# Two-layer recurrence: the second layer's state update moves from VectorE to ScalarE, and its chunk work is spread one step wider

## The chip, the cores and the metric

The kernel runs as one launch on the 8 cores of one Trainium2 chip. Each core takes one of 8 sequences through the whole network; the cores exchange nothing. The metric is the device time of the slowest core in microseconds (us). Besides TensorE, VectorE (DVE), ScalarE (ACT), GpSimd (POOL) and the DMA queues of SyncE (SP), each of which takes its own instructions in order, there is no other clockwork: engines wait for one another on semaphores only.

## The reference

A sequence has 512 steps of 128 features. Three parts come one after the other, with layer norms: a memory filter (`_L0_attn`), six layers of local attention with gated feed-forward (`_L0_ffn`), and a part with a recurrence of two layers (`_L1_attn`) that ends in a mixture of 8 experts (`_L1_ffn`). The change lies in the recurrence:

```python
def lru_layer(x, Wi, Wif, Whf, bhf, h0):
    ni = jnp.tanh(jnp.einsum('btd,hd->bth', x, Wi))
    fi = jnp.einsum('btd,hd->bth', x, Wif)
    ...
    def step(h, inp):
        ni_t, fi_t = inp
        g = jax.nn.sigmoid(h @ Whf.T + bhf + fi_t)
        h_next = h + g * (jnp.tanh(ni_t) - h)
        return (h_next, h_next)
...
for i in range(2):
    h = lru_layer(h, lWi[i], lWif[i], lWhf[i], lbhf[i], l_init_hidden[i])
```

Each step needs the h of the step before it, in a product with `Whf`, a sigmoid and a mix; the second layer reads the first layer's h.

## The kernel before

Features lie on the 128 partitions, steps along the free axis. `stage_recurrence` holds the recurrence and what follows it; each engine has a block of its own, and in each a loop over `s` writes out step after step by hand. At `s` the first layer (n = 0) does its step s and the second layer (n = 1) its step s - LAG (`cells(s)`), with LAG = CH + 5 = 21. The second layer gets its input in chunks of CH = 16 steps.

The state is not h but v, h less tanh(tanh(.)) of the step's input (`tn`). With k = 1 - g = sigmoid(-a) a step is v(t+1) = k(t) v(t) + d(t), where d, `step_to`, is the difference of neighbouring columns of `tn`, made ahead for a whole chunk (`change`). In the names of the rows below:

- **product**, TensorE: four 32-column matrix products (eight instructions in the trace) that add `scaled_w` times k(t-1) to column t of `a0even`/`a0odd` (first layer) or `a1even`/`a1odd` (second). The columns already hold bias, `Wif` times the input and `Whf` times `tn`. It waits for k(t-1) and `scaled_w` of step t-1.
- **sigmoid**, ScalarE (L1694): k(t) into `factor`, straight from that column.
- **scan**, VectorE (L1834): reads two columns of `factor` and of `state`, writes v(t+1) into `state`. It waits until `kept_scaled[n]` is 2(t+1): sigmoid t and scaling t both count it up.
- **scaling**, VectorE (L1788, `scale_weights`): `scaled_w(t)` = `Whf` with v(t) on its rows. It waits for v(t), `v_done[n]`. The product that uses it is that of t+1.

VectorE's order in a step is scan 0, scan 1, scaling 0, scaling 1. At the last step of a chunk VectorE adds v and `tn` to h of the first layer (L1843). In the next chunk's first four steps TensorE makes the second layer's input (`ni1`, which waits for h), the `Wif` part, the bias and the `Whf` part, in places AT_INPUT, AT_FORGET, AT_BIAS, AT_HIDDEN = 0 to 3; ScalarE makes the two tanh, and VectorE the differences (L1798, AT_CHANGE = 3). `beside` puts entry work of the sequence's next quarter (norms and gate inputs of 128 steps, "units") between the steps; it leaves out the four AT steps.

ScalarE elsewhere has activations with scale and bias read from memory, one value per partition; the closest to the new one is the normalisation at L865:

```python
act.activation(xn[:, :], z[:, :], ACT.Identity, scale=vec[:, g, 2 * FCH:2 * FCH + 1],
```

Of the kernel before, what the change touches and what calls it, by code (L numbers as in the profile page):

```python
# [8 lines left out]
ALU = mybir.AluOpType  # L9
# [5 lines left out]
P = 128  # L15
# [1260 lines left out]
def stage_recurrence(nc, ins, keep):  # L1276
    CH = 16
    NCH = SEQ // CH
    LAG = CH + 5
    COLS = 32  # L1280
    UNITS = SEQ // P
    HALF = SEQ // 2
# [2 lines left out]
    EPS = 1e-5  # L1285
    HI, LO = 0, 1

    AT_INPUT, AT_FORGET, AT_BIAS, AT_HIDDEN = 0, 1, 2, 3
    AT_TANH, AT_TANH_TANH, AT_CHANGE, AT_H = 1, 2, 3, CH - 1

    (TOTAL, DEVIATION, SQUARE, COPY, VARIANCE, FLOOR, DIAG, SPREAD, SCALE, SQUARE_X, RMS, RMS_FLOOR_AT, RMS_DIAG, RMS_SPREAD, NORMED,
     CANDIDATE, TANH, TANH_TANH) = 0, 2, 4, 5, 6, 8, 11, 13, 15, 17, 19, 21, 24, 26, 28, 30, 32, 33
# [10 lines left out]
    with ExitStack() as ctx:  # L1303
# [173 lines left out]
        def _(pe):  # L1477
# [137 lines left out]
            for s in range(SEQ + LAG):  # L1615
                for n, t in cells(s):

                    if t:
                        pe.wait_ge(kept_scaled[n], 2 * t)
                        product(column(n, t), scaled_w[n][:, (t - 1) % 2, :], kept_part[n][:, t - 1:t], False, True).then_inc(a_ps[n], 1)  # L1620
                r = making(s, AT_INPUT)
                if r is not None:

                    pe.wait_ge(h_made, r + 1)
                    steps = slice(r * CH, (r + 1) * CH)
                    product(ni1[:, steps], w[:, W_I[1], :], h0[:, steps], True, True).then_inc(ni1_in, 1)
                r = making(s, AT_FORGET)
                if r is not None:
                    product(a1[r % 2][:, 0:CH], w[:, W_IF[1], :], h0[:, r * CH:(r + 1) * CH], True, False)
                r = making(s, AT_BIAS)  # L1630
                if r is not None:
                    product(a1[r % 2][:, 0:CH], bias[:, 1, :], ones[:, 0:CH], False, False)
# [38 lines left out]
        @block.scalar  # L1671
        def _(act):
            def early(u, k):
                if k == SQUARE:
                    entry.act_square(act, u)
                if k == COPY:
                    entry.act_copy(act, u)
                if k == SQUARE_X:
                    entry.act_square_x(act, u)
                if k == TANH and u > 1:  # L1680
                    entry.act_tanh(act, u)
                if k == TANH_TANH and u > 1:
                    entry.act_tanh_tanh(act, u)

            act.activation(shg[:, 0, 0, 0:1], ones[:, 0:1], ACT.Sigmoid)

            for s in range(SEQ + LAG):
                for n, t in cells(s):

                    if t:  # L1690
                        act.wait_ge(a_ps[n], t)
                    else:
                        act.wait_ge(a_in[n], 1)
                    act.activation(factor[n][:, 1, t:t + 1], column(n, t), ACT.Sigmoid, scale=-1.0).then_inc(kept_scaled[n], 1)  # L1694
                r = making(s, AT_TANH)
                if r is not None:
                    act.wait_ge(ni1_in, r + 1)
                    act.activation(ni[:, :], ni1[:, r * CH:(r + 1) * CH], ACT.Tanh).then_inc(ni1_done, 1)
                r = making(s, AT_TANH_TANH)
                if r is not None:  # L1700
                    act.wait_ge(ni1_done, r + 1)
                    act.activation(tn[:, 1, r * CH + 1:(r + 1) * CH + 1], ni[:, :], ACT.Tanh).then_inc(tn1_done, 1)
                beside(s, early)

            for b in range(2):
                act.wait_ge(cell_ps, 2 * b + 1)
                act.activation(half(na, b), cell_bank[b][:, 0:HALF], ACT.Tanh).then_inc(tanh_made, 1)
                act.wait_ge(tanh_made, 2 * b + 1)
                act.activation(half(tt, b), half(na, b), ACT.Tanh).then_inc(tanh_made, 1)
                act.wait_ge(cell_ps, 2 * b + 2)  # L1710
                act.activation(half(ga, b), gate_bank[b][:, 0:HALF], ACT.Sigmoid, bias=vec[:, 3:4]).then_inc(ga_done, 1)
            for b in range(2):
                act.wait_ge(dev2_in, b + 1)
                act.activation(half(sq2, b), work_bank[b][:, 0:HALF], ACT.Square).then_inc(squared2, 1)
            for b in range(2):
                act.activation(half(yc2, b), work_bank[b][:, 0:HALF], ACT.Copy).then_inc(copied2, 1)
            for b in range(2):
                act.wait_ge(logit_ps, b + 1)
                act.activation(logit[:, 2 * b:2 * b + 2, :], cell_bank[b][:, 0:2 * E].rearrange("p (k e) -> p k e", e=E), ACT.Copy).then_inc(logit_done, 1)
            act.wait_ge(routed, 2)  # L1720
            act.activation(low[:, :, :], score[:, :, :], ACT.Sigmoid).then_inc(logit_done, 1)
            act.activation(high[:, :, :], score[:, :, :], ACT.Sigmoid, scale=-1.0).then_inc(logit_done, 1)
            for b in range(2):
                act.wait_ge(sh_ps, 2 * b + 1)
                act.activation(shg[:, b, :, :], gate_bank[b][:, :].rearrange("p (i t) -> p i t", i=2), ACT.Sigmoid).then_inc(sg_sh_done, 1)
            act.wait_ge(turned_ps, 1)
            act.activation(gates[:, :], cell_bank[0][:, :], ACT.Copy).then_inc(gates_in, 1)

            def rounded(n):
                act.wait_ge(xs_done, n + 1)  # L1730
# [53 lines left out]
        def _(dve):  # L1784
# [36 lines left out]
            dve.wait_ge(zeroed, 3)  # L1821
            begin(0)
            for s in range(SEQ + LAG):
                for n, t in cells(s):

                    dve.wait_ge(kept_scaled[n], 2 * (t + 1))
                    size = P if n == 0 else CH
                    if t % size == 0:

                        dve.wait_ge(delta[n], t // size + 1)  # L1830
                    if t % size == size - 1:

                        dve.wait_ge(delta[n], min(t // size + 2, SEQ // size))
                    dve.tensor_tensor_scan(state[n][:, BEFORE:TO, t + 1], factor[n][:, :, t], state[n][:, V:TO + 1, t], 0.0,  # L1834
                                           ALU.mult, ALU.add).then_inc(v_done[n], 1)
                for n, t in cells(s):
                    if t + 1 < SEQ:
                        scale_weights(n, t + 1)
                if s % CH == AT_H and s < SEQ:

                    r = s // CH
                    dve.wait_ge(v_done[0], (r + 1) * CH + 1)
                    dve.tensor_tensor(h0[:, r * CH:(r + 1) * CH], v[0][:, r * CH + 1:(r + 1) * CH + 1],  # L1843
                                      tn[:, 0, r * CH + 2:(r + 1) * CH + 2], ALU.add).then_inc(h_made, 1)
                r = making(s, AT_CHANGE)
                if r is not None:
                    dve.wait_ge(tn1_done, r + 1)
                    change(1, max(r * CH - 1, 0), SEQ if (r + 1) * CH == SEQ else (r + 1) * CH - 1).then_inc(delta[1], 1)
                    if r == 0:
                        begin(1)  # L1850
# [283 lines left out]
```

## Time and profile before

| | |
|---|---|
| median of 3 runs | 999.22 us (994.64 to 999.77) |
| profiled execution | 1005.22 us, span of its slowest core 1003.4 us |
| spans of the 8 cores | 983.3 to 1003.4 us |
| first sigmoid of the recurrence | 606.3 us from the start of the span |
| work behind the recurrence begins | 943.8 us |
| busy over the span | PE 84%, DVE 84%, ACT 66%, POOL 48% |

The recurrence takes a third of the time. All times of rows are from the start of the span, on the slowest core, core 3. The stages before and behind the recurrence are the same program in both kernels.

### The profile page before, as it was taken

Reading aid. Unit: us, or ns where it says so; the run is one execution under the profiler, and the core shown is the slowest. Engines: PE = TensorE matmul, PEld = TensorE weight load, DVE = VectorE, ACT = ScalarE, POOL = GpSimd, SP = SyncE. Lnnn points to the kernel's source line nnn. Section 1 sums busy time; section 2 is a strip of 40 time slices with the busy share of each in tenths; the row PEclk is TensorE's granted clock in tenths of the full one; section 3 lists DMA queues with packets and bytes.
Section 4 is the critical chain, followed back from the end, with each engine's and each line's share of the span. In section 5 each row is a group of like instructions: output and inputs, shape, how many; then the busy total and the mean of one; then the engine's idle time right before and its main releaser. Section 6 shows DMA issues by size and latency. Waiting matters only on the chain. (4 is left out here: it accounts for less than half of the span.)

```text
span 1003.4 us, 37604 instructions; the slowest of 8 cores (983.3 to 1003.4 us)
## 1 busy us (share of the span) xinstructions
PE 839.0 (84%) x14714; PEld 667.7 (67%) x14714; DVE 843.5 (84%) x3314; ACT 661.7 (66%) x2474; POOL 476.9 (48%) x480
## 2 busy tenths in 40 slices
PE   7356989998997999999999876888788777777686
PEld 3234768877785887788778765666666666666453
DVE  7276888897897889789989637999999999999775
ACT  1125888997996999799889853554554555555333
POOL 0279979987996988899889510000000000000102
PEclk9668999999998999999999985555555555555689
DMA  4213020311303032030221001000000000000000
GB/s 115 69 22 74 12 62 12 86 50 25 75 12 62 12 85 58 16 76 11 65 60 30 12 2 30 5 4 4 5 4 4 4 4 5 4 4 5 1 1 10
DMA packets 16544, 30.07 MB, mean 30 GB/s; under 512 B 4056, under 2 KB 7408, under 8 KB 16368
## 3 DMA queue, kind: packets, MB, share of 16 engines
q1 hardware_dynamic: 16368, 27.68, 11.3%
q8 instruction: 116, 1.90, 0.8%
q14 instruction: 60, 0.49, 0.2%
HBM read 21.12 MB, written 0.26 MB: 21 GB/s over the span
## 5 line engine op out<-in xcount | busy, mean ns | idle before, releaser
L1788 DVE TENSOR_SCALAR sb_rec_scaled_w<-sb_keep_lru_w,sb_rec_state 128x128 f32<-128x128 f32 x1024 | 247.0, 282 | 1.6
L821 ACT ACTIVATE sb_lay_prob<-ps_lay_bankS,sb_lay_nmax,sb_lay_rn 128x128 f32<-128x128 f32 x384 | 172.0, 476 | 5.4 <-DVE sb_lay_nmax L1127 5.0
L564 PE MATMUL ps_lay_bankA<-sb_keep_wqkv,sb_lay_xs 128*128 128x512 f32 x432 | 143.1, 443 | 27.9 <-DVE sb_keep_wqkv L1038 14.4
L954 POOL TENSOR_TENSOR sb_lay_rn<-sb_lay_floor,sb_keep_power 128x8 f32<-128x8 f32 x96 | 160.5, 1672 | 4.2
L1834 DVE TENSOR_TENSOR_SCAN sb_rec_state<-sb_rec_factor,sb_rec_state 128x2 f32<-128x2 f32 x1024 | 144.3, 161 | 13.6 <-ACT sb_rec_factor L1694 5.7
L962 POOL TENSOR_TENSOR sb_lay_rot<-sb_lay_rot,sb_lay_rotb 128x512 f32<-128x512 f32 x96 | 125.9, 1322 | 0.4 <-DVE sb_lay_rotb L1084 0.4
L564 PEld LDWEIGHTS ps_lay_bankA<-sb_keep_wqkv,sb_lay_xs 128*128 128x128 f32 x432 | 74.7, 200 | 42.1 <-issue 14.7
L1481 PE MATMUL ps_keep_a0even<-sb_rec_factor,sb_rec_scaled_w 128*32 128x1 f32 x2040 | 72.9, 202 | 29.1 <-ACT sb_rec_factor L1694 6.9
L1481 PE MATMUL ps_keep_a0odd<-sb_rec_factor,sb_rec_scaled_w 128*32 128x1 f32 x2048 | 73.1, 202 | 26.3 <-DVE sb_rec_scaled_w L1788 4.9
L1694 ACT ACTIVATE sb_rec_factor<-ps_keep_a0even 128x1 f32<-128x1 f32 x256 | 44.2, 173 | 75.1 <-PE ps_keep_a0even L1481 74.8
L1694 ACT ACTIVATE sb_rec_factor<-ps_keep_a0odd 128x1 f32<-128x1 f32 x256 | 44.2, 173 | 71.1 <-PE ps_keep_a0odd L1481 71.0
L1481 PEld LDWEIGHTS ps_keep_a0even<-sb_rec_factor,sb_rec_scaled_w 128*32 128x32 f32 x2040 | 51.9, 142 | 51.9 <-DVE sb_rec_scaled_w L1788 30.9
L821 ACT ACTIVATION_READ_ACCUMULATOR sb_lay_prob<-ps_lay_bankS,sb_lay_nmax,sb_lay_rn 128x1 f32 x384 | 85.3, 222 | 0.0
L1764 POOL TENSOR_TENSOR sb_rec_base<-sb_keep_x,sb_keep_xn 128x256 f32<-128x256 f32 x2 | 1.7, 838 | 175.2 <-DVE sb_rec_state L1834 175.2
L1481 PEld LDWEIGHTS ps_keep_a0odd<-sb_rec_factor,sb_rec_scaled_w 128*32 128x32 f32 x2048 | 52.1, 142 | 48.6 <-DVE sb_rec_scaled_w L1788 33.4
L176 POOL TENSOR_TENSOR sb_rec_in_rstd<-sb_rec_in_var,sb_keep_power 128x1 f32<-128x1 f32 x4 | 2.2, 545 | 160.3 <-DVE sb_rec_in_var L172 160.3
L1481 PE MATMUL ps_rec_a1odd<-sb_rec_factor,sb_rec_scaled_w 128*32 128x1 f32 x2048 | 72.3, 200 | 4.7 <-ACT sb_rec_factor L1694 4.4
L785 ACT ACTIVATE sb_lay_sq<-ps_lay_bankA 128x512 f32<-128x512 f32 x96 | 60.3, 629 | 22.8 <-PE ps_lay_bankA L564 22.8
L1078 DVE TENSOR_TENSOR sb_lay_rot<-ps_lay_bankA,sb_lay_tab 128x512 f32<-128x512 f32 x96 | 65.5, 682 | 11.0 <-ACT sb_lay_sq L785 5.4
L1481 PE MATMUL ps_rec_a1even<-sb_rec_factor,sb_rec_scaled_w 128*32 128x1 f32 x2040 | 72.2, 201 | 0.8 <-ACT sb_rec_factor L1694 0.5
L1084 DVE TENSOR_TENSOR sb_lay_rotb<-ps_lay_bankA,sb_lay_tab 128x256 f32<-128x256 f32 x192 | 71.5, 413 | 1.0 <-POOL sb_lay_rot L962 1.0
L1109 DVE TENSOR_REDUCE sb_lay_ss<-sb_lay_sq 128x8 f32<-128x512 f32 x96 | 64.8, 676 | 0.1
(351 smaller groups left out, 2195.5 us busy)
## 6 DMA issues: line engine op xcount, KB each, us to landing
sb_keep_wraw<-att_wqkv SPq DMA_DIRECT2D x36, 256.0 KB, 5.7
sb_lay_vmix<-sb_lay_vtok SPq DMA_DIRECT2D x48, 128.0 KB, 2.3
sb_lay_wo<-att_wo SPq DMA_DIRECT2D x6, 512.0 KB, 4.5
sb_lay_w<-ffn_w SPq DMA_DIRECT2D x6, 384.0 KB, 4.9
sb_keep_wraw<-moe_w SPq DMA_DIRECT2D x6, 256.0 KB, 5.4
sb_lay_w<-ffn_w SPq DMA_DIRECT2D x6, 192.0 KB, 5.2
sb_lay_scale<-att_scale SPq DMA_DIRECT2D x6, 128.0 KB, 6.0
sb_keep_lru_w<-lru_w SPq DMA_DIRECT2D x1, 576.0 KB, 6.4
```

The costliest lines, as they stand in the source:

```text
L564: last = pe.matmul(bank[:, :], xs[a][:, i % 2, :], wqkv[c][:, j, :], start=(n == 0), stop=(n == 2))
L785: act.activation(sq[:, j % 2, :], bankA[j % 2][:, :], ACT.Square).then_inc(sq_done, 1)
L821: last = act.activation(prob[:, place, :], bankS[:, q % 2, k * P:(k + 1) * P], ACT.Exp, bias=nmax[:, place:place + 1], scale=rn[:, i % 2, ...
L954: pool.tensor_tensor(rn[:, i % 2, j, :], floor[:, i % 2, j, :], keep["power"][:, 0:1].broadcast_to([P, HB]), ALU.pow).then_inc(rn_done, 1)
L962: pool.tensor_tensor(rot[:, i % 2, j, :], rot[:, i % 2, j, :], rotb[:, j % 2, :], ALU.add).then_inc(added, 1)
L1078: dve.tensor_tensor(rot[:, i % 2, j, :].rearrange("p (h e) -> p h e", e=DH), part, cos, ALU.mult).then_inc(rot_cos, 1)
L1084: last = dve.tensor_tensor(rotb[:, j % 2, :].rearrange("p (h e) -> p h e", e=DH)[:, :, a:a + H2], part[:, :, c:c + H2], sin, ALU.mult)
L1109: dve.tensor_reduce(ss[:, i % 2, j, :], sq[:, j % 2, :].rearrange("p (h e) -> p h e", e=DH), AX.X, ALU.add).then_inc(ss_done, 1)
L1481: last = pe.matmul(out[m:m + COLS, :], weights[:, m:m + COLS], src, start=start, stop=stop, skip_group_check=True)
L1694: act.activation(factor[n][:, 1, t:t + 1], column(n, t), ACT.Sigmoid, scale=-1.0).then_inc(kept_scaled[n], 1)
L1788: dve.tensor_scalar(scaled_w[n][:, t % 2, :], w[:, W_HF[n], :], v[n][:, t:t + 1], None, ALU.mult).then_inc(kept_scaled[n], 1)
L1834: dve.tensor_tensor_scan(state[n][:, BEFORE:TO, t + 1], factor[n][:, :, t], state[n][:, V:TO + 1, t], 0.0, ALU.mult, ALU.add).then_inc(v_d ...
```

## The change

The second layer's scan is taken off VectorE. ScalarE moves v on in its place, with one activation of one column (`advance`), Identity with scale k(t) and bias d(t) from memory, right behind the second layer's sigmoid of the same step. It keeps the scan's waits: `kept_scaled[1]` at 2(t+1), and `delta[1]` at a chunk's ends. VectorE's order in a step becomes scaling 1, scan 0, scaling 0. LAG is 22. The chunk's products come in the order bias, input, `Wif` part, nothing, `Whf` part (steps 0, 1, 2, 4), the two tanh and the differences one step later each, and the differences stand between scan and scaling of the first layer.

```diff
-    LAG = CH + 5
+    LAG = CH + 6
...
-    AT_INPUT, AT_FORGET, AT_BIAS, AT_HIDDEN = 0, 1, 2, 3
-    AT_TANH, AT_TANH_TANH, AT_CHANGE, AT_H = 1, 2, 3, CH - 1
+    AT_BIAS, AT_INPUT, AT_FORGET, AT_HIDDEN = 0, 1, 2, 4
+    AT_TANH, AT_TANH_TANH, AT_CHANGE, AT_H = 2, 3, 4, CH - 1
...
+            def advance(t):
+
+                act.wait_ge(kept_scaled[1], 2 * (t + 1))
+                if t % CH == 0:
+
+                    act.wait_ge(delta[1], t // CH + 1)
+                if t % CH == CH - 1:
+
+                    act.wait_ge(delta[1], min(t // CH + 2, SEQ // CH))
+                act.activation(v[1][:, t + 1:t + 2], v[1][:, t:t + 1], ACT.Identity, scale=kept_part[1][:, t:t + 1],
+                               bias=step_to[1][:, t:t + 1]).then_inc(v_done[1], 1)
+
...
+                if 0 <= s - LAG < SEQ:
+                    advance(s - LAG)
...
-                for n, t in cells(s):
-
-                    dve.wait_ge(kept_scaled[n], 2 * (t + 1))
...
-                    dve.tensor_tensor_scan(state[n][:, BEFORE:TO, t + 1], factor[n][:, :, t], state[n][:, V:TO + 1, t], 0.0,
-                                           ALU.mult, ALU.add).then_inc(v_done[n], 1)
-                for n, t in cells(s):
-                    if t + 1 < SEQ:
-                        scale_weights(n, t + 1)
+                if 0 < s - LAG < SEQ:
+                    scale_weights(1, s - LAG)
+                if s < SEQ:
+                    dve.wait_ge(kept_scaled[0], 2 * (s + 1))
...
+                    dve.tensor_tensor_scan(state[0][:, BEFORE:TO, s + 1], factor[0][:, :, s], state[0][:, V:TO + 1, s], 0.0,
+                                           ALU.mult, ALU.add).then_inc(v_done[0], 1)
+                r = making(s, AT_CHANGE)
+                if r is not None:
+                    dve.wait_ge(tn1_done, r + 1)
+                    change(1, max(r * CH - 1, 0), SEQ if (r + 1) * CH == SEQ else (r + 1) * CH - 1).then_inc(delta[1], 1)
+                if s + 1 < SEQ:
+                    scale_weights(0, s + 1)
```

The order in which ScalarE takes its instructions, first as before, where a chunk begins (steps 0 and 1 of a chunk; `a0` is the first layer's sigmoid, `a1` the second's, L1698 and L1702 the two tanh):

```order
L1694 ACTIVATE sb_rec_factor<-ps_keep_a0even 128x1
L1694 ACTIVATE sb_rec_factor<-ps_rec_a1even 128x1
L1698 ACTIVATE sb_rec_ni<-ps_rec_ni 128x16
L1694 ACTIVATE sb_rec_factor<-ps_keep_a0even 128x1
L1694 ACTIVATE sb_rec_factor<-ps_rec_a1even 128x1
L1702 ACTIVATE sb_keep_tn<-sb_rec_ni 128x16
```

And in the changed kernel, where the sigmoid has become L1706, the two tanh L1712 and L1716, and L1694 is the advance (steps 2 and 3 of a chunk):

```order
L1706 ACTIVATE sb_rec_factor<-ps_keep_a0even 128x1
L1706 ACTIVATE sb_rec_factor<-ps_rec_a1even 128x1
L1694 ACTIVATE sb_rec_state<-sb_rec_state,sb_rec_factor 128x1
L1712 ACTIVATE sb_rec_ni<-ps_rec_ni 128x16
L1706 ACTIVATE sb_rec_factor<-ps_keep_a0even 128x1
L1706 ACTIVATE sb_rec_factor<-ps_rec_a1even 128x1
L1694 ACTIVATE sb_rec_state<-sb_rec_state,sb_rec_factor 128x1
L1716 ACTIVATE sb_keep_tn<-sb_rec_ni 128x16
```

A third ScalarE instruction stands in each step between the second layer's sigmoid and the next one of the first layer.

VectorE before, around the chunk's differences (L1798); the scan is named SCALAR_TENSOR_TENSOR here and TENSOR_TENSOR_SCAN in the trace:

```order
L1834 SCALAR_TENSOR_TENSOR sb_rec_state<-sb_rec_factor,sb_rec_state 128x2 x2
L1788 TENSOR_SCALAR sb_rec_scaled_w<-sb_keep_lru_w,sb_rec_state 128x128 x2
L1798 TENSOR_TENSOR sb_rec_state<-sb_keep_tn 128x16
L1834 SCALAR_TENSOR_TENSOR sb_rec_state<-sb_rec_factor,sb_rec_state 128x2 x2
L1788 TENSOR_SCALAR sb_rec_scaled_w<-sb_keep_lru_w,sb_rec_state 128x128 x2
```

The same place of the changed kernel (scan L1848, scaling L1802, differences L1812):

```order
L1848 SCALAR_TENSOR_TENSOR sb_rec_state<-sb_rec_factor,sb_rec_state 128x2
L1812 TENSOR_TENSOR sb_rec_state<-sb_keep_tn 128x16
L1802 TENSOR_SCALAR sb_rec_scaled_w<-sb_keep_lru_w,sb_rec_state 128x128 x2
L1848 SCALAR_TENSOR_TENSOR sb_rec_state<-sb_rec_factor,sb_rec_state 128x2
L1802 TENSOR_SCALAR sb_rec_scaled_w<-sb_keep_lru_w,sb_rec_state 128x128 x2
```

One scan is gone from each step, the pair of scalings is now the first layer's of one step and the second layer's of the next, and the differences stand between a scan and the scaling that needs it.

## Rows read from the trace of the kernel before

**Rows 1.** The page: its head, and the chain that ended last by engine and line.

```profile
span 1003.4 us, 37604 instructions; the slowest of 8 cores (983.3 to 1003.4 us)
...
DVE 27%; PE 8%; ACT 2%; issue 2%; POOL 0%; DVEq 0%; POOLq 0%; ACTq 0%
DVE sb_rec_scaled_w L1788 16%; DVE sb_rec_state L1834 9%; ACT sb_rec_factor L1694 1%; PE ps_keep_a0even L1481 1%; PE ps_rec_ni L1481 1%; PE ps_rec_a1odd L1481 1%; PE ps_keep_a0odd L1481 1%; DVE sb_rec_xpart L1951 0%; ACT sb_rec_sg L1740 0%; DVE sb_rec_state L1798 0%; PE ps_rec_norm L184 0%; DVE sb_rec_h L1843 0%; DVE sb_rec_xs L1945 0%; PE ps_rec_ni L1584 0%; PE ps_rec_norm L167 0%
```

**Rows 2.** Busy time by stretch: length, engines' busy us (instructions), granted clock, DMA.

```profile
core 3: us, PE busy (x) PEld busy (x) DVE busy (x) ACT busy (x) POOL busy (x), PEclk, DMA share, GB/s
...
619.70:930.80 311.10, 249.32 (x8836) 203.59 (x8836) 302.65 (x2037) 167.54 (x1050) 2.18 (x4) 0.50 0.02 4
```

**Rows 3.** Timeline of VectorE, both layers: start, length, instruction, count, idle before.

```profile
806.86 0.28 DVE L1834 TENSOR_TENSOR_SCAN sb_rec_state<-sb_rec_factor,sb_rec_state 128x2 f32<-128x2 f32 x2
807.06 0.47 DVE L1788 TENSOR_SCALAR sb_rec_scaled_w<-sb_keep_lru_w,sb_rec_state 128x128 f32<-128x128 f32 x2
807.45 0.28 DVE L1834 TENSOR_TENSOR_SCAN sb_rec_state<-sb_rec_factor,sb_rec_state 128x2 f32<-128x2 f32 x2
```

**Rows 4.** Timeline of all engines with the first layer alone.

```profile
611.65 0.17 ACT L1694 ACTIVATE sb_rec_factor<-ps_keep_a0even 128x1 f32<-128x1 f32 x1 [0.41 <-PE ps_keep_a0even L1481]
611.86 0.16 DVE L1834 TENSOR_TENSOR_SCAN sb_rec_state<-sb_rec_factor,sb_rec_state 128x2 f32<-128x2 f32 x1
611.88 0.29 PE L1481 MATMUL ps_keep_a0even<-sb_rec_factor,sb_rec_scaled_w 128*32 128x1 f32 x8 [0.29 <-ACT sb_rec_factor L1694]
612.05 0.28 DVE L1788 TENSOR_SCALAR sb_rec_scaled_w<-sb_keep_lru_w,sb_rec_state 128x128 f32<-128x128 f32 x1
612.23 0.17 ACT L1694 ACTIVATE sb_rec_factor<-ps_keep_a0even 128x1 f32<-128x1 f32 x1 [0.41 <-PE ps_keep_a0even L1481]
```

**Rows 5.** Timeline of all engines where a chunk of 16 steps begins.

```profile
802.55 0.17 ACT L1694 ACTIVATE sb_rec_factor<-ps_keep_a0even 128x1 f32<-128x1 f32 x1 [0.22 <-PE ps_keep_a0even L1481]
...
802.85 0.17 DVE L1843 TENSOR_TENSOR sb_rec_h<-sb_rec_state,sb_keep_tn 128x16 f32<-128x16 f32 x1
...
803.07 0.31 PE L1481 MATMUL ps_rec_ni<-sb_rec_h,sb_keep_lru_w 128*32 128x16 f32 x8 [0.38 <-DVE sb_rec_h L1843]
...
803.54 0.17 ACT L1694 ACTIVATE sb_rec_factor<-ps_keep_a0even 128x1 f32<-128x1 f32 x1 [0.61 <-PE ps_keep_a0even L1481]
803.64 0.17 ACT L1694 ACTIVATE sb_rec_factor<-ps_rec_a1odd 128x1 f32<-128x1 f32 x1
...
805.52 0.17 DVE L1798 TENSOR_TENSOR sb_rec_state<-sb_keep_tn 128x16 f32<-128x16 f32 x1
...
812.46 0.17 ACT L1694 ACTIVATE sb_rec_factor<-ps_keep_a0even 128x1 f32<-128x1 f32 x1 [0.22 <-PE ps_keep_a0even L1481]
```

**Rows 6.** Groups by line and shape: count, busy us, mean ns of one, idle before.

```profile
L1788 DVE TENSOR_SCALAR sb_rec_scaled_w<-sb_keep_lru_w,sb_rec_state 128x128 f32<-128x128 f32 x1024 | 247.0, 282 | 1.6
...
L1685 ACT ACTIVATE sb_rec_shg<-sb_keep_ones 128x1 f32<-128x1 f32 x1 | 0.2, 203 | 0.0
```

**Rows 7.** Single lines, L865 and L193: duration in ns, least, median, most.

```profile
L865 ACT ACTIVATE sb_lay_xn<-sb_lay_z,sb_lay_vec x24: 496/550/561, 122.7 to 598.3; 128x128 f32<-128x128 f32 x24
...
L193 ACT ACTIVATE sb_lay_in_sq<-sb_keep_x x2: 298/334/369, 571.8 to 586.9; 128x128 f32<-128x128 f32 x2
L193 ACT ACTIVATE sb_rec_in_sq<-sb_keep_x x2: 303/304/304, 681.2 to 764.4; 128x128 f32<-128x128 f32 x2
```

**Rows 8.** Timeline of all engines around one L865 that had waited.

```profile
320.99 0.28 DVE L1183 TENSOR_TENSOR sb_lay_z<-sb_lay_yc,ps_lay_bankW 128x128 f32<-128x128 f32 x1
...
321.31 0.50 ACT L865 ACTIVATE sb_lay_xn<-sb_lay_z,sb_lay_vec 128x128 f32<-128x128 f32 x1 [4.38 <-DVE sb_lay_z L1183]
...
321.71 0.58 ACT L832 ACTIVATE sb_lay_oT<-ps_lay_bankO 128x512 f32<-128x512 f32 x1
```

**Rows 9.** The second layer's sigmoid, L1694, and VectorE behind the recurrence.

```profile
L1694 ACT ACTIVATE sb_rec_factor<-ps_rec_a1even x256: 168/173/174, 619.8 to 934.1; 128x1 f32<-128x1 f32 x128
...
943.79 1.29 DVE L1856 TENSOR_TENSOR sb_rec_hid<-sb_rec_state,sb_keep_tn 128x256 f32<-128x256 f32 x2
```

More of the change, by code:

```diff
@@ L1620, in _ @@
                         product(column(n, t), scaled_w[n][:, (t - 1) % 2, :], kept_part[n][:, t - 1:t], False, True).then_inc(a_ps[n], 1)
+                r = making(s, AT_BIAS)
+                if r is not None:
+                    product(a1[r % 2][:, 0:CH], bias[:, 1, :], ones[:, 0:CH], True, False)
                 r = making(s, AT_INPUT)
@@ L1628, in _ @@
                 if r is not None:
[L1629 to L1632, printed above, removed]
+                    product(a1[r % 2][:, 0:CH], w[:, W_IF[1], :], h0[:, r * CH:(r + 1) * CH], False, False)
                 r = making(s, AT_HIDDEN)
@@ L1823, in _ @@
             for s in range(SEQ + LAG):
-                for n, t in cells(s):
-                    dve.wait_ge(kept_scaled[n], 2 * (t + 1))
[L1827 to L1833, printed above, removed]
-                    dve.tensor_tensor_scan(state[n][:, BEFORE:TO, t + 1], factor[n][:, :, t], state[n][:, V:TO + 1, t], 0.0,
-                                           ALU.mult, ALU.add).then_inc(v_done[n], 1)
-                for n, t in cells(s):
-                    if t + 1 < SEQ:
-                        scale_weights(n, t + 1)
+                if 0 < s - LAG < SEQ:
+                    scale_weights(1, s - LAG)
+                if s < SEQ:
+                    dve.wait_ge(kept_scaled[0], 2 * (s + 1))
+                    if s % P == 0:
+                        dve.wait_ge(delta[0], s // P + 1)
+                    if s % P == P - 1:
+                        dve.wait_ge(delta[0], min(s // P + 2, UNITS))
+                    dve.tensor_tensor_scan(state[0][:, BEFORE:TO, s + 1], factor[0][:, :, s], state[0][:, V:TO + 1, s], 0.0,
+                                           ALU.mult, ALU.add).then_inc(v_done[0], 1)
+                r = making(s, AT_CHANGE)
+                if r is not None:
+                    dve.wait_ge(tn1_done, r + 1)
+                    change(1, max(r * CH - 1, 0), SEQ if (r + 1) * CH == SEQ else (r + 1) * CH - 1).then_inc(delta[1], 1)
+                if s + 1 < SEQ:
+                    scale_weights(0, s + 1)
                 if s % CH == AT_H and s < SEQ:
@@ L1844, in _ @@
                                       tn[:, 0, r * CH + 2:(r + 1) * CH + 2], ALU.add).then_inc(h_made, 1)
[L1845 to L1850, printed above, removed]
+                if s == CH + AT_CHANGE:
+                    begin(1)
                 beside(s, early)
```

## Prediction

> **What bounds the kernel now.** I read the share of each engine in the chain that ended last, then the stretch of the recurrence, then the instructions of single steps.
>
> The profiled execution took 1005.22 us, with a span of 1003.4 us and so 1.8 us around it. VectorE has the largest part of the chain, 27% of the span, with the weight scaling at 16% and the scan at 9% [rows 1]. The stretch in which both layers run, 619.7 to 930.8 us, has VectorE busy for 302.65 of 311.10 us; TensorE's granted clock is 0.50 there, the lower of its two levels, 1.2 GHz [rows 2]. The first layer's steps 21 to 511 lie in it, so 490 steps take 0.635 us each.
>
> One undisturbed step with both layers takes 0.59 us (scan at 806.86, next at 807.45). In it VectorE issues two scans and two scalings. The first scaling starts 0.20 us after the first scan began, and the two scalings take 0.39 us [rows 3]. This is the whole step: VectorE paces it.
>
> Two other rows say how much can be won. First, with one layer alone the step still takes 0.58 us: sigmoid at 611.65, its product at 611.88, next sigmoid at 612.23. That is the loop of ScalarE and TensorE, 0.23 + 0.35 us, and VectorE is not in it, since scan and scaling of a step are needed only one product later [rows 4]. Second, in that same stretch a scaling starts 0.19 us after its scan (611.86, 612.05) although no second scan stands between them [rows 4]. So the 0.20 us between scan and scaling is the wait for the scan's result, and the second layer's scan sits in its shadow. **Taking that scan off VectorE frees nothing in an ordinary step**: scaling, scan, wait, scaling is still 0.20 + 0.20 + 0.20, about 0.59 us.
>
> **The change part by part.** *Chunk work.* Every 16 steps take 9.91 us (sigmoids at 802.55 and 812.46) against 16 x 0.59 = 9.44. Of the excess, 0.40 us is one step of 0.99 us: the product that makes the second layer's input waits on TensorE for h (started 802.85) until 803.07, and the next first-layer product stands behind it. Another 0.1 us or so is the difference at 805.52, which VectorE runs between two pairs and which after the change falls into the shadow behind the first scan [rows 5]. The change issues the input product one step later, when h is there, so this stall goes. h still takes a slot, at most its 0.17 us. That frees 9.91 - 9.61 = 0.30 to 0.47 us a chunk, over some 31 chunks 9 to 15 us, if VectorE goes on setting the pace. The bias product of the first such step waits for nothing on the path. The lag grows by one step, +0.58 us.
>
> *The advance on ScalarE.* 512 activations of one column, with scale and bias each read from memory, are new. No row is exactly this one. The nearest without such operands is one column from memory: 203 ns [rows 6]. The nearest with both, at the same function, is the 128x128 normalisation at L865: 496 ns at the least, 550 in the median, where the same shape without operands took 304 [rows 7]. The 496 is of an instruction that had waited for VectorE, as the advance will: the result ended at 320.99 + 0.28 and it began at 321.31 and ran 0.50 us, so the operands were not fetched during the wait [rows 8]. Both operands thus cost 0.19 us, and I take 203 + (496 - 304) = **395 ns**. Lower end 203 ns, if they cost nothing at one column; upper end 203 + (550 - 304) = 449 ns. A milder lower end, with the slowest plain square, 369 ns, against 496, is 330 ns [rows 7].
>
> The Trainium skill, "ScalarE: Activation LUTs", section "What ACT_TABLE_LOAD costs", gives 186 ns for an activation with immediate scale and bias plus 0.833 ns a column, and about 93 ns for each operand of one value per partition; an advance would then be an estimated 373 ns, and the sum below would be +50 us rather than +61. This case's trace agrees on the operands: 0.19 us for the two.
>
> *The new loop.* What matters is what the advance waits for. Its wait counts both the second layer's sigmoid and its scaling of the same step; the scaling of the next step waits for the advance. So scaling, advance, scaling form a closed loop: 0.282 us the scaling [rows 6], 0.035 from VectorE's end to ScalarE's start (321.27 to 321.31, 0.04 by these rounded rows) [rows 8], 0.395 the advance, 0.035 back to VectorE (611.65 + 0.173 to 611.86, again 0.04 rounded) [rows 4, 9]: **0.747 us a step** against 0.59. Before, the second layer's scan and scaling followed one another on VectorE and no such round trip existed.
>
> Do the other loops stay below it? VectorE 0.59. First layer, 0.58. ScalarE: two-operand work lets the next instruction begin 0.40 us after its start at 128 columns (321.31, 321.71) [rows 8], which less 0.10 for the 127 columns (304 - 203) is 0.30; the next sigmoid 0.10 later (803.54, 803.64) [rows 5]; its result and release 0.21: 0.61 us from advance to advance. So ScalarE waits some 0.14 us a step for the scaling. Behind the waiting advance stand the next sigmoids of both layers on ScalarE, and behind the late scaling the first layer's scan and scaling on VectorE; so the slower loop carries the first layer with it.
>
> *What hides the rest.* Every chunk item named above now fits in the 0.15 us by which a step of VectorE or of TensorE and ScalarE is shorter than 0.747, so the 9 to 15 us freed are not on the path that sets the end. The entry work of units 2 and 3 cost about 311.1 - 490 / 16 x 9.91 = 7.6 us before [rows 2, 5]; most of it fits in the same slack. I keep 2 us of it, bounds 0 and 7.6.
>
> *The sum.* The second layer's first sigmoid stood at 619.8 [rows 9]. One step later it is at 620.4, the first advance after its result at 620.6. Then 511 x 0.747 = 381.7 and 2 for the entry work: the last advance starts at 1004.3, ends and releases VectorE at 1004.7. Before, the work behind the recurrence began at 943.79 [rows 9]. The difference is **+61 us**; what follows is unchanged. The profiled execution would become 1066 us. It lay 6 us above the median of the runs shown, 999.22, so on that median I predict **1060 us**.
>
> **The rivals.** *A, faster:* the operands cost nothing at one column. Then the new loop is 0.282 + 0.07 + 0.203 = 0.555 us, VectorE's 0.59 goes on setting the pace, and the chunk stalls are really won: -12 + 0.6, 988 us. It decides below an advance of 0.59 - 0.35 = 0.24 us. For it speaks that no one-column instruction with operands is in the trace; against it, that 24 of 24 at L865 took 496 ns or more [rows 7].
>
> *B, about one operand's price:* an advance of 203 + 96 = 299 ns gives a loop of 0.651, 332.7 instead of 381.7 us, +12, 1011 us. The 96 is half of the 192 above; for it speaks only that the two fetches might overlap.
>
> *C, slower still:* the operands cost what the median at L865 says, 449 ns, the loop 0.801 and 409 us, and the entry work keeps its 7.6 us: +94, 1093 us. Against it: in the median rows the instruction had started behind another one, in the 496 ns ones it had not.
>
> *D, the change frees VectorE and nothing else happens:* VectorE is only 0.01 us above the loop of the first layer, so even an advance that cost nothing would leave the ordinary step at 0.58; its time is A's or some 5 us (490 x 0.01) less, 983 us. I count it within A.
>
> **How the numbers follow.** The forecast with the advance between 365 and 449 ns has 0.80, A with D 0.07, B 0.06, C 0.07. The 365 (304 replaced by the 334 median of the same square in the layers) [rows 7] gives a loop of 0.717, 15 us less than the sum, 1045; a little more entry work hidden brings it to 1043. The 449 adds 28: 1088. To take in errors of a few us in the start and the median the range goes from 1036 to 1088, which leaves out A, B and C. Changes under 0.5%, 5 us here, can't be told from none. Faster by more: 0.07. Within: 0.02, between A and B. Slower: 0.91.
>
> **What would show it.** After the change the advance should show about 395 ns; two sigmoids of the first layer 0.75 us apart in nearly all steps with no 0.99 us step at the chunks; VectorE idle before the second layer's scaling, released by the advance; ScalarE idle before the advance, released by the scaling; and VectorE's busy share in the stretch down to some 0.59 / 0.75. An advance near 200 ns, or a scan of the first layer every 0.59 us, would make the prediction wrong. So would an advance that begins earlier than the end of its scaling.

## Result and profile after

The changed kernel takes 1060.24 us in the median (1058.53 to 1063.07, 4 runs) against 999.22 us before; the ratio of the two is put at 1.0632, with a 95% interval of 1.0597 to 1.0666. Five runs that took 2 to 5% longer than the others of their kernel are left out of all times here and below (1021.24, 1036.13 and 1044.91 us of the kernel before, 1082.53 of the run "move alone", 1085.87 of the run "joint count"). The prediction said 1060, range 1036 to 1088, slower. The profiled execution took 1060.12 us with a span of 1058.1 us, on core 4.

First the page of the changed kernel: its head, the chain that ended last by engine and by line, and three groups (count, busy us, mean ns of one, idle time before them and what ended most of it).

```profile
span 1058.1 us, 37555 instructions; the slowest of 8 cores (1043.5 to 1058.1 us)
...
ACT 18%; DVE 17%; PE 5%; issue 3%; DVEq 0%; POOL 0%; POOLq 0%; another core or an unknown queue 0%; ACTq 0%
ACT sb_rec_state L1694 17%; DVE sb_rec_scaled_w L1802 14%; PE ps_keep_a0even L1481 1%; ACT sb_rec_factor L1706 1%; DVE sb_rec_xpart L1964 0%; ACT sb_rec_sg L1754 0%; DVE sb_rec_state L1848 0%; PE ps_rec_norm L184 0%; PE ps_keep_a0odd L1481 0%; DVE sb_rec_xs L1958 0%; DVE sb_rec_h L1860 0%; PE ps_rec_ni L1584 0%; PE ps_rec_a1odd L1481 0%; PE ps_keep_a0even L1584 0%; ACT sb_rec_xpart L1747 0%
...
L1802 DVE TENSOR_SCALAR sb_rec_scaled_w<-sb_keep_lru_w,sb_rec_state 128x128 f32<-128x128 f32 x1024 | 293.0, 286 | 53.6 <-ACT sb_rec_state L1694 9.7
L1694 ACT ACTIVATE sb_rec_state<-sb_rec_state,sb_rec_factor 128x1 f32<-128x1 f32 x512 | 197.8, 386 | 95.1 <-DVE sb_rec_scaled_w L1802 90.0
...
L1848 DVE TENSOR_TENSOR_SCAN sb_rec_state<-sb_rec_factor,sb_rec_state 128x2 f32<-128x2 f32 x512 | 80.2, 157 | 4.8 <-ACT sb_rec_factor L1706 2.7
```

ScalarE, which had 2% of the chain before [rows 1], has 18% now, and the new line, the advance L1694, has 17% by itself. It shares the chain with the scaling (L1802); the scan (L1848), 9% before, is down to 0%. Of the 95.1 us for which ScalarE sat idle ahead of advances, 90.0 ended with a scaling of VectorE. The stretch with both layers, in which VectorE was busy for 302.65 of 311.10 us [rows 2], is this one (length, engines' busy us with their instructions, TensorE's granted clock, DMA):

```profile
614.80:980.90 366.10, 283.20 (x8828) 212.39 (x8824) 321.25 (x1545) 272.31 (x1537) 2.53 (x4) 0.50 0.01 4
```

It is 366.1 us long, VectorE is busy for 88% of it, ScalarE's busy time has grown from 167.54 to 272.31 us, and the granted clock is 0.50, the 1.2 GHz level, as before. The steps themselves, ScalarE and then VectorE (start, length, instruction, count, idle before and releaser):

```profile
845.19 0.15 ACT L1706 ACTIVATE sb_rec_factor<-ps_keep_a0even 128x1 f32<-128x1 f32 x1
845.27 0.17 ACT L1706 ACTIVATE sb_rec_factor<-ps_rec_a1odd 128x1 f32<-128x1 f32 x1
845.64 0.39 ACT L1694 ACTIVATE sb_rec_state<-sb_rec_state,sb_rec_factor 128x1 f32<-128x1 f32 x1 [0.20 <-DVE sb_rec_scaled_w L1802]
845.93 0.15 ACT L1706 ACTIVATE sb_rec_factor<-ps_keep_a0even 128x1 f32<-128x1 f32 x1
```

```profile
844.97 0.64 DVE L1802 TENSOR_SCALAR sb_rec_scaled_w<-sb_keep_lru_w,sb_rec_state 128x128 f32<-128x128 f32 x2
845.52 0.16 DVE L1848 TENSOR_TENSOR_SCAN sb_rec_state<-sb_rec_factor,sb_rec_state 128x2 f32<-128x2 f32 x1
845.71 0.64 DVE L1802 TENSOR_SCALAR sb_rec_scaled_w<-sb_keep_lru_w,sb_rec_state 128x128 f32<-128x128 f32 x2
846.26 0.15 DVE L1848 TENSOR_TENSOR_SCAN sb_rec_state<-sb_rec_factor,sb_rec_state 128x2 f32<-128x2 f32 x1
```

First-layer sigmoids are 0.74 us apart (845.19, 845.93), where a step took 0.59 [rows 3]. The two scalings on one VectorE row used to take 0.47 us together [rows 3]; now the row is 0.64 us long, since the second of them, the second layer's, starts late. It starts when the advance is through: 845.64 + 0.39 = 846.03, and 845.71 + 0.64 - 0.29 = 846.06. The advance at 845.64 had itself waited 0.20 us for such a scaling, the one that ended at 844.97 + 0.64 = 845.61. So this is the loop: scaling 0.286, release 0.036, advance 0.386, release 0.034, together 0.742 us.

At a chunk's start ScalarE shows this (one first-layer sigmoid per step, left out is the rest):

```profile
828.87 0.15 ACT L1706 ACTIVATE sb_rec_factor<-ps_keep_a0even 128x1 f32<-128x1 f32 x1
...
829.62 0.16 ACT L1712 ACTIVATE sb_rec_ni<-ps_rec_ni 128x16 f32<-128x16 f32 x1
829.68 0.16 ACT L1706 ACTIVATE sb_rec_factor<-ps_keep_a0even 128x1 f32<-128x1 f32 x1
...
830.36 0.20 ACT L1716 ACTIVATE sb_keep_tn<-sb_rec_ni 128x16 f32<-128x16 f32 x1
830.46 0.15 ACT L1706 ACTIVATE sb_rec_factor<-ps_keep_a0even 128x1 f32<-128x1 f32 x1
...
831.10 0.15 ACT L1706 ACTIVATE sb_rec_factor<-ps_keep_a0even 128x1 f32<-128x1 f32 x1
```

The 0.99 us step [rows 5] is gone. Instead the two tanh go ahead of the first-layer sigmoid in two steps, which become 0.81 and 0.78 us, and the third is 0.64: together 2.23 = 3 x 0.742. The advances stay at their distance, and 16 steps take 11.87 us, exactly 16 x 0.742. The first and last advance, and the work behind the recurrence (duration least, median and most; start times):

```profile
L1694 ACT ACTIVATE sb_rec_state<-sb_rec_state,sb_rec_factor x512: 386/386/388, 615.3 to 997.7; 128x1 f32<-128x1 f32 x171
```

```profile
998.10 1.29 DVE L1869 TENSOR_TENSOR sb_rec_hid<-sb_rec_state,sb_keep_tn 128x256 f32<-128x256 f32 x2 [0.46 <-ACT sb_rec_state L1694]
```

From the first sigmoid of the recurrence (601.24 in this execution) to the first advance are 14.1 us and to the work behind it 396.9 us; before the latter were 943.79 - 606.3 = 337.5 us [rows 9]. The recurrence has become 59.4 us longer, and the medians differ by 61.0.

### The profile page after: what moved, and what is told of

It reads as the page before. It is cut to its first block and busy times, and to the rows that moved or that the text cites. A ratio compares the mean times of both kernels' runs of the same rounds, so it can differ in the third digit from the quotient of the medians.

```text
span 1058.1 us, 37555 instructions; the slowest of 8 cores (1043.5 to 1058.1 us)
## 1 busy us (share of the span) xinstructions
PE 865.0 (82%) x14665; PEld 676.7 (64%) x14714; DVE 859.2 (81%) x2802; ACT 773.2 (73%) x2986; POOL 477.1 (45%) x480
## 3 DMA queue, kind: packets, MB, share of 16 engines
q1 hardware_dynamic: 16368, 27.68, 10.9%
## 5 line engine op out<-in xcount | busy, mean ns | idle before, releaser
L1802 DVE TENSOR_SCALAR sb_rec_scaled_w<-sb_keep_lru_w,sb_rec_state 128x128 f32<-128x128 f32 x1024 | 293.0, 286 | 53.6 <-ACT sb_rec_state L1694 9.7
L1694 ACT ACTIVATE sb_rec_state<-sb_rec_state,sb_rec_factor 128x1 f32<-128x1 f32 x512 | 197.8, 386 | 95.1 <-DVE sb_rec_scaled_w L1802 90.0
L1848 DVE TENSOR_TENSOR_SCAN sb_rec_state<-sb_rec_factor,sb_rec_state 128x2 f32<-128x2 f32 x512 | 80.2, 157 | 4.8 <-ACT sb_rec_factor L1706 2.7
L1481 PEld LDWEIGHTS ps_rec_a1odd<-sb_rec_factor,sb_rec_scaled_w 128*32 128x32 f32 x2048 | 52.0, 141 | 21.0 <-DVE sb_rec_scaled_w L1802 9.0
```

The source lines that it names most:

```text
L1481: last = pe.matmul(out[m:m + COLS, :], weights[:, m:m + COLS], src, start=start, stop=stop, skip_group_check=True)
L1694: act.activation(v[1][:, t + 1:t + 2], v[1][:, t:t + 1], ACT.Identity, scale=kept_part[1][:, t:t + 1], bias=step_to[1][:, t:t + 1]).then_i ...
L1802: dve.tensor_scalar(scaled_w[n][:, t % 2, :], w[:, W_HF[n], :], v[n][:, t:t + 1], None, ALU.mult).then_inc(kept_scaled[n], 1)
L1848: dve.tensor_tensor_scan(state[0][:, BEFORE:TO, s + 1], factor[0][:, :, s], state[0][:, V:TO + 1, s], 0.0, ALU.mult, ALU.add).then_inc(v_d ...
```

## Experiments

Each ran beside the kernel before, which took 997.7 us beside the chunk half alone, no operands, one operand and own counter, and 999.0 beside the other three. The *stretch* is the time from the first sigmoid to the work behind the recurrence. The advance, the step and the 16 steps are medians of the profiled execution (the 16 steps without the chunks that have entry work beside them); for the two counter runs the step is half of the two-step chain that is read below. The edits are shown against the changed kernel, the last one against the chunk half alone; `...` stands for lines left out.

| run | time, us | ratio to before, 95% | advance, ns | step, us | 16 steps, us | stretch, us |
|---|---|---|---|---|---|---|
| before | 997.7, 999.0 | | none | 0.587 | 9.91 | 337.5 |
| changed | 1060.2 | 1.0632 (1.0597 to 1.0666) | 386 | 0.742 | 11.87 | 396.9 |
| chunk half alone | 990.8 | 0.9933 (0.9907 to 0.9958) | none | 0.588 | 9.60 | 329.3 |
| move alone | 1059.9 | 1.0605 (1.0564 to 1.0646) | 386 | 0.742 | 11.87 | 396.8 |
| no operands | 987.3 | 0.9893 (0.9867 to 0.9919) | 203 | 0.587 | 9.50 | 327.7 |
| one operand | 1015.9 | 1.0187 (1.0158 to 1.0215) | 294 | 0.650 | 10.42 | 354.4 |
| own counter | 1048.1 | 1.0531 (1.0487 to 1.0575) | 386 | 0.70 | 11.52 | 386.3 |
| joint count | 1032.8 | 1.0332 (1.0300 to 1.0364) | 386 | 0.69 | 11.09 | 375.3 |
| chunk half, GpSimd | 986.3 | 0.9870 (0.9847 to 0.9893) | none | 0.592 | 9.50 | 326.2 |

The theory: the loop of scaling and advance sets the step, and it is that long because of the price of two operands from memory. The rivals: ScalarE's own time, or the chunk half.

**No operands.** The state of the second layer is simply halved in each step here.

```diff
-                act.activation(v[1][:, t + 1:t + 2], v[1][:, t:t + 1], ACT.Identity, scale=kept_part[1][:, t:t + 1],
-                               bias=step_to[1][:, t:t + 1]).then_inc(v_done[1], 1)
+                act.activation(v[1][:, t + 1:t + 2], v[1][:, t:t + 1], ACT.Identity, scale=0.5).then_inc(v_done[1], 1)
```

> The changed kernel with the advance's scale a constant 0.5 and no bias, so that the second layer's state is halved in each step and neither forget factor nor input enter it; waits unchanged. Theory (the two operands from memory cost the advance about 0.19 us): advance about 200 ns, scaling-advance loop 0.56 us, VectorE paces again at 0.59, chunk stalls gone, 985 to 992 us, faster than before. Rival (the cost is the extra hop over another engine and its waits, not the operands): advance still over 300 ns, 1030 to 1060 us.

987.28 us (985.28 to 987.93): the theory's range. **One operand**, where the second layer's state lacks its input:

```diff
-                act.activation(v[1][:, t + 1:t + 2], v[1][:, t:t + 1], ACT.Identity, scale=kept_part[1][:, t:t + 1],
-                               bias=step_to[1][:, t:t + 1]).then_inc(v_done[1], 1)
+                act.activation(v[1][:, t + 1:t + 2], v[1][:, t:t + 1], ACT.Identity, scale=kept_part[1][:, t:t + 1]).then_inc(v_done[1], 1)
```

> The changed kernel with the advance's scale from memory but no bias, so that the second layer's input differences are left out of its state; waits unchanged. Theory (each operand costs about 0.095 us): advance about 290 ns, loop 0.64 to 0.65 us, 1006 to 1014 us, half of the loss and more taken back. Rival (the price is for any operand from memory at all, or the two fetches are paid only together): 385 ns and 1060 us, or 200 ns and under 992 us.

1015.91 us (1014.52 to 1018.81), 2 us above the range. The group of the advance without operands, with one, and with both (the page above):

```profile
L1694 ACT ACTIVATE sb_rec_state<-sb_rec_state 128x1 f32<-128x1 f32 x512 | 103.8, 203 | 27.1 <-DVE sb_rec_scaled_w L1801 3.1
```

```profile
L1694 ACT ACTIVATE sb_rec_state<-sb_rec_state,sb_rec_factor 128x1 f32<-128x1 f32 x512 | 150.7, 294 | 54.4 <-DVE sb_rec_scaled_w L1801 3.1
```

203, 294, 386 ns: 91 ns for the first operand, 92 for the second. With one operand the step is 0.650 us, as 0.294 + 0.356 gives for the same loop; the time missed by 2 us because entry work cost more than expected at this pace: from the first advance on 511 x 0.650 = 332, of the stretch of 354.4 some 8 us are left over beside the first 14, and 7.2 of them lie in the eight chunks with entry work (10.9 to 12.1 us each, against 10.42). Without operands the loop would be 0.56, and the step is 0.587, VectorE's. Its row there shows the point on which the prediction rested, that the scan taken away leaves no gap:

```profile
800.17 0.16 DVE L1847 TENSOR_TENSOR_SCAN sb_rec_state<-sb_rec_factor,sb_rec_state 128x2 f32<-128x2 f32 x1
800.36 0.48 DVE L1801 TENSOR_SCALAR sb_rec_scaled_w<-sb_keep_lru_w,sb_rec_state 128x128 f32<-128x128 f32 x2
800.76 0.15 DVE L1847 TENSOR_TENSOR_SCAN sb_rec_state<-sb_rec_factor,sb_rec_state 128x2 f32<-128x2 f32 x1
```

One scan, two scalings, and 0.59 us from scan to scan, with 0.19 from the scan to its scaling: the same as with two scans [rows 3]. The step alone could not show this, as the first layer's own loop of 0.58 us [rows 4] would have stopped a gain of more than 0.01; the 0.19 us in the row does.

**The advance's own counter.** The advance waits for its sigmoid and for the advance before it, not for the scaling.

```diff
-                act.wait_ge(kept_scaled[1], 2 * (t + 1))
+                act.wait_ge(kept1, t + 1)
+                act.wait_ge(v_done[1], t + 1)
...
-                        pe.wait_ge(kept_scaled[n], 2 * t)
+                        if n:
+                            pe.wait_ge(kept1, t)
+                        pe.wait_ge(kept_scaled[n], t if n else 2 * t)
...
-                    act.activation(factor[n][:, 1, t:t + 1], column(n, t), ACT.Sigmoid, scale=-1.0).then_inc(kept_scaled[n], 1)
+                    act.activation(factor[n][:, 1, t:t + 1], column(n, t), ACT.Sigmoid, scale=-1.0).then_inc(kept1 if n else kept_scaled[0], 1)
```

> The changed kernel with the advance waiting for the second layer's sigmoid and for the advance before it, no longer for the scaling of the same step (two counters in place of one). Theory (scaling, advance, scaling is the loop that sets 0.742 us): the next longer loop takes over, scaling to product to sigmoid to advance over two steps, 0.34 + 0.35 + 0.21 + 0.42 = 1.32 us, so 0.65 to 0.66 a step, 1012 to 1022 us. Rival (ScalarE's own time for an activation with two operands sets the step, whatever it waits for): still 0.74 a step, 1056 to 1063 us.

1048.05 us (1043.69 to 1055.87): faster than the changed kernel, so the wait did count, but far less than expected. The two-step chain that took over is 1.40 us long, not 1.32. It makes 511 x 0.70 = 358 of the 371.8 us from the first advance to the last; of the other 14 some 8 lie in the chunks with entry work, and the rest in ordinary chunks, which take anything from 11.20 us (16 x 0.70) to 11.95. So here the chunk items do not all hide. All engines in the chain (start, length, instruction, count):

```profile
844.96 0.39 ACT L1699 ACTIVATE sb_rec_state<-sb_rec_state,sb_rec_factor 128x1 f32<-128x1 f32 x1
845.13 0.53 DVE L1807 TENSOR_SCALAR sb_rec_scaled_w<-sb_keep_lru_w,sb_rec_state 128x128 f32<-128x128 f32 x2
...
845.81 0.29 PE L1482 MATMUL ps_rec_a1even<-sb_rec_factor,sb_rec_scaled_w 128*32 128x1 f32 x8
...
846.15 0.17 ACT L1711 ACTIVATE sb_rec_factor<-ps_rec_a1even 128x1 f32<-128x1 f32 x1
...
846.36 0.39 ACT L1699 ACTIVATE sb_rec_state<-sb_rec_state,sb_rec_factor 128x1 f32<-128x1 f32 x1
```

Advance at 844.96, its scaling (second in the row of 845.13) to 845.66, product at 845.81, sigmoid 846.15, advance 846.36. Scaling to product takes 0.15 us. Since a product now waits for two counters, an instruction that only waits stands ahead of it on TensorE's queue (line 1623, count, duration in ns):

```profile
L1623 PEldq EVENT_SEMAPHORE  x511: 51/51/51, 610.6 to 981.6; - x171
```

**Joint count.** The same without a second counter: the sigmoid counts 2, the scaling 1, so that 3t + 2 can't be reached without sigmoid t.

```diff
-                act.wait_ge(kept_scaled[1], 2 * (t + 1))
+                act.wait_ge(kept_scaled[1], 3 * t + 2)
+                act.wait_ge(v_done[1], t + 1)
...
-                        pe.wait_ge(kept_scaled[n], 2 * t)
+                        pe.wait_ge(kept_scaled[n], (2 + n) * t)
...
-                    act.activation(factor[n][:, 1, t:t + 1], column(n, t), ACT.Sigmoid, scale=-1.0).then_inc(kept_scaled[n], 1)
+                    act.activation(factor[n][:, 1, t:t + 1], column(n, t), ACT.Sigmoid, scale=-1.0).then_inc(kept_scaled[n], 1 + n)
```

> As the run in which the advance no longer waits for the scaling, but without a second counter: the second layer's sigmoid counts 2 and its scaling 1 on the one counter, the advance waits for 3t + 2, the product for 3t, so TensorE again has one wait in a product. Theory (the extra wait instruction on TensorE's queue, 0.05 us and some 0.13 us on the two-step chain product, product, sigmoid, advance, sigmoid, made that run 0.70 us a step in place of 0.65): 0.62 to 0.66 us a step, 1008 to 1022 us. Rival (that chain is 1.40 us for two steps by itself): 0.69 to 0.71 a step, 1040 to 1050 us.

1032.75 us in the median (1032.52 to 1034.61): between the two expectations. TensorE's wait instruction is gone and the scaling releases the product within 0.06 us, but now ScalarE has one, ahead of each of the second layer's sigmoids:

```profile
L1704 ACTq EVENT_SEMAPHORE  x511: 17/17/17, 611.9 to 971.9; - x171
```

```profile
840.76 0.39 ACT L1695 ACTIVATE sb_rec_state<-sb_rec_state,sb_rec_factor 128x1 f32<-128x1 f32 x1
840.87 0.59 DVE L1803 TENSOR_SCALAR sb_rec_scaled_w<-sb_keep_lru_w,sb_rec_state 128x128 f32<-128x128 f32 x2
...
841.52 0.29 PE L1481 MATMUL ps_rec_a1even<-sb_rec_factor,sb_rec_scaled_w 128*32 128x1 f32 x8
...
841.93 0.17 ACT L1707 ACTIVATE sb_rec_factor<-ps_rec_a1even 128x1 f32<-128x1 f32 x1
...
842.14 0.39 ACT L1695 ACTIVATE sb_rec_state<-sb_rec_state,sb_rec_factor 128x1 f32<-128x1 f32 x1
```

Product to sigmoid takes 0.41 us (841.52, 841.93) where it took 0.35 [rows 4]. Advance to advance over two steps is 1.38 us: 0.42 + 0.34 + 0.41 + 0.21. That the wait instruction makes the 0.06 us is argued from its place ahead of these sigmoids, not shown by a run. Less the 0.06 the chain is the 1.32 that was expected of both runs. The 0.69 us a step makes 353 of the 360.8 us between the first and the last advance; most of the other 8 lie in the chunks with entry work. So the loop behind the first one is this chain; that it would be 0.66 us a step without a wait instruction anywhere is worked out from these two, and no run shows it.

**The two halves.** The chunk half alone keeps both scans on VectorE:

```diff
+                for n, t in cells(s):
...
+                    dve.tensor_tensor_scan(state[n][:, BEFORE:TO, t + 1], factor[n][:, :, t], state[n][:, V:TO + 1, t], 0.0,
+                                           ALU.mult, ALU.add).then_inc(v_done[n], 1)
...
-                if 0 <= s - LAG < SEQ:
-                    advance(s - LAG)
```

> The chunk half of the change alone: lag 22, input product one step later, bias first, the differences behind the scans; both scans stay on VectorE. Theory (the whole loss is the second layer's advance on ScalarE; the chunk stall of 0.40 us was on the path while VectorE paced at 0.59 us): 16 steps in 9.5 to 9.65 us instead of 9.91, no step of 0.99 us, 8 to 12 us faster than before, 988 to 992 us. Rival (the stall was only a wait that another one takes over, so the chunk half is worth nothing or costs): 16 steps in 9.9 us, 997 to 1002 us.

990.83 us (988.2 to 993.98), 7 us less than the kernel before beside it where 8 to 12 were expected (in the stretch 8.2), and 16 steps take 9.60 us. It beats both kernels. ScalarE at a chunk's start, and one chunk on:

```profile
788.94 0.17 ACT L1694 ACTIVATE sb_rec_factor<-ps_keep_a0even 128x1 f32<-128x1 f32 x1 [0.22 <-PE ps_keep_a0even L1481]
...
789.53 0.17 ACT L1694 ACTIVATE sb_rec_factor<-ps_keep_a0even 128x1 f32<-128x1 f32 x1 [0.22 <-PE ps_keep_a0even L1481]
...
790.21 0.17 ACT L1694 ACTIVATE sb_rec_factor<-ps_keep_a0even 128x1 f32<-128x1 f32 x1 [0.31 <-PE ps_keep_a0even L1481]
...
798.54 0.17 ACT L1694 ACTIVATE sb_rec_factor<-ps_keep_a0even 128x1 f32<-128x1 f32 x1 [0.22 <-PE ps_keep_a0even L1481]
```

No step of 0.99 us is left; the longest, 0.68, is the one with h on VectorE. The one with the differences, four steps on, is as long (0.67 in the median): behind two scans they are not hidden. These two make up what 16 steps take beyond 16 x 0.59. The move alone has the advance, and the old lag and chunk places:

```diff
-    LAG = CH + 6
+    LAG = CH + 5
...
-    AT_BIAS, AT_INPUT, AT_FORGET, AT_HIDDEN = 0, 1, 2, 4
-    AT_TANH, AT_TANH_TANH, AT_CHANGE, AT_H = 2, 3, 4, CH - 1
+    AT_INPUT, AT_FORGET, AT_BIAS, AT_HIDDEN = 0, 1, 2, 3
+    AT_TANH, AT_TANH_TANH, AT_CHANGE, AT_H = 1, 2, 3, CH - 1
```

> The other half of the change alone: the advance on ScalarE and VectorE's order scaling 1, scan 0, scaling 0, but lag 21 and the chunk work in the places of before (input product at a chunk's first step, differences after the scalings). Theory (the loop of 0.742 us sets the step and the chunk stall of 0.40 us fits into its slack of 0.15 us twice over): 16 steps 11.87 to 12.0 us, 1058 to 1065 us, the chunk half worth 0 to 4 us here although it is worth 8 us with both scans on VectorE. Rival (the two halves add up): 8 to 10 us above the changed kernel, 1068 to 1072 us.

1059.92 us (1056.27 to 1063.55), as expected if the loop hides the chunk items, with 16 steps in 11.87 us and a stretch within 0.1 us of the changed kernel's. So the halves don't add up: the chunk half is worth 8.2 us of the stretch beside VectorE's pace of 0.587 and nothing beside a loop of 0.742.

**The chunk half, with h and the differences on GpSimd.**

```diff
-                    dve.wait_ge(tn1_done, r + 1)
-                    change(1, max(r * CH - 1, 0), SEQ if (r + 1) * CH == SEQ else (r + 1) * CH - 1).then_inc(delta[1], 1)
...
+                    pool.wait_ge(tn1_done, r + 1)
+                    pool.tensor_tensor(step_to[1][:, first:last], tn[:, 1, first + 1:last + 1], tn[:, 1, first + 2:last + 2],
+                                       ALU.subtract).then_inc(delta[1], 1)
...
+                    pool.tensor_tensor(h0[:, r * CH:(r + 1) * CH], v[0][:, r * CH + 1:(r + 1) * CH + 1],
+                                       tn[:, 0, r * CH + 2:(r + 1) * CH + 2], ALU.add).then_inc(h_made, 1)
```

> The chunk half alone (both scans on VectorE), with h of the first layer and the second layer's differences made by GpSimd instead of VectorE. Theory (VectorE sets 0.587 us a step and pays 0.09 us for each of the two once a chunk): 16 steps 9.40 to 9.45 us instead of 9.60, 5 to 6 us below the chunk half alone, 984 to 987 us. Rival (GpSimd's result comes too late for the input product, or it slows VectorE): a step of 0.7 us or more at each chunk, 990 us or above.

986.33 us (985.22 to 987.99), 1.3% below before and the fastest of the kernels that leave nothing out. It is 0.10 us a chunk better than the chunk half alone rather than 0.15 to 0.20. The rest is in one step, while GpSimd makes h:

```profile
787.88 0.48 DVE L1805 TENSOR_SCALAR sb_rec_scaled_w<-sb_keep_lru_w,sb_rec_state 128x128 f32<-128x128 f32 x2
...
788.47 0.54 DVE L1805 TENSOR_SCALAR sb_rec_scaled_w<-sb_keep_lru_w,sb_rec_state 128x128 f32<-128x128 f32 x2
788.51 0.22 POOL L1774 TENSOR_TENSOR sb_rec_h<-sb_rec_state,sb_keep_tn 128x16 f32<-128x16 f32 x1 [6.76 <-DVE sb_rec_state L1848]
```

The second scaling begins 0.26 us after the first instead of 0.20 (a row of 0.54 us for 0.48). In all 30 chunks with both layers this second scaling starts 0 to 4 ns after the end of GpSimd's addition, and the scaling under way takes some 340 ns where others take 280. So VectorE waits there for GpSimd's instruction; what the two share no run shows.

## Why the prediction was right

**The scan in the shadow: right, and shown.** Without operands the scan is off VectorE, the advance is cheap, the step is the 0.587 us of before, and the scan's row still has its 0.19 us to the scaling. What is won there, 337.5 - 327.7 us of the stretch, is won at the chunks: 16 steps take 9.50 us for 9.91, some 12 us over 31 chunks, of which one step more of lag and dearer entry work (10.0 us for 7.6) take back a part.

**The price of the advance: right, 9 ns too high.** 395 ns by the rows, 386 measured, 203, 294 and 386 with none, one and two operands. The Trainium skill, "ScalarE: Activation LUTs", section "What ACT_TABLE_LOAD costs", has about 93 ns for each such operand, and the trace agrees to 2 ns. The 373 ns estimated from it is 13 ns short: its 187 ns for one column without operands compares with 203 here.

**The loop: right.** 0.747 us predicted, 0.742 measured, with the advance 9 ns shorter and the scaling 4 ns longer than taken. That it is this loop and not ScalarE's own time is shown twice: both runs that took the scaling out of the advance's wait had the same 386 ns and a shorter step.

**What stays hidden: right for the chunks, a little short for the entry work.** The move alone shows the chunk half worth nothing here, as predicted. The entry work keeps some 3 us rather than 2: 396.9 less 14.1, less 511 x 0.742, less the last advance; and the eight chunks with entry work are 3.4 us longer together than eight others.

**The sum: +59.4 us in the stretch against +61.** Loop -2.6, entry work +1, the rest the start. That 1060 was met to a quarter of a microsecond is luck: these errors partly cancel, and the single runs of either kernel lie some 5 us apart. The profiled execution was to become 1066 us and was 1060.12, since its recurrence began 5.1 us earlier (601.24 for 606.3), in a part that the change does not touch.

**Signs named in advance that came out differently.** VectorE's idle time ahead of the scalings did appear, 53.6 us against 1.6 before [rows 6], but only 9.7 us of it is put down to the advance, 22 times; in the steps with both layers the idle piece is hidden in a long row of two scalings and has to be read from its length. VectorE's busy share was to fall to 0.79, it fell to 0.88: I had counted 0.59 us of slots to a step, but with the second scaling started late the rows overlap less and show 0.65 us of 0.742 busy. ScalarE's wait was 0.20 us rather than 0.14: the next two sigmoids came 0.03 us sooner than assumed (845.64, 845.93; 845.19, 845.27), and the row counts as idle also the 0.035 us of release that the prediction had put among ScalarE's own time.

**Where the expectations of the runs missed.** Twice the two-step chain was expected at 1.32 us and was 1.40 and 1.38, each time with a wait instruction in it that the edit itself had brought in; for the first it is shown, as scaling to product fell back to 0.06 us without it. Over 511 steps that makes some 20 and 15 us; entry and chunk work came on top, with 14 and 8 us.

## What to carry to other kernels

Before moving an instruction off the engine that sets the pace, look whether it stands in the shadow of a wait there; here 0.20 us passed between scan and scaling with or without it. Then close the loop that the move makes: every wait that now crosses engines is a term, and a counter that two producers share makes the consumer wait for both. And measure the halves of a change apart: the one that helped by 0.7% alone was worth nothing beside the one that cost 6%.

## What the runs showed of the hardware

An Identity activation of one column takes 203 ns from memory, 294 with scale from memory and 386 with scale and bias. A second counter in a product's wait brought 511 wait instructions of 51 ns onto TensorE's queue and lengthened scaling to product from 0.06 to 0.15 us; a sigmoid that counted by 2 while waiting got one of 17 ns of its own and came 0.06 us later. While GpSimd made a 16-column addition, VectorE's second scaling began 0.06 us later than in other steps, within 4 ns of the addition's end in 30 of 30 chunks; what the two share is open.
